# Gated cross-attention block: x transposed by the host with Wq centred on chip, the mask written by ScalarE, a rebuilt opening, the feed-forward one step later

## The diff under test

- The host hands in x a second time, transposed. Wq has its mean over the input features taken away on chip (a matmul with 1/512, then subtractions), so that x itself can be projected; ScalarE multiplies Q by the reciprocal deviation when it takes it from PSUM. The transposes of x, their eviction and the normalised copy go.
- The mask is multiplied out once and then copied into the scores' bank by ScalarE in each step.
- The feed-forward's four matmuls of a tile come one step later, right after the scores.
- The reciprocal roots of both LayerNorms are taken on ScalarE by Ln and Exp and one Newton step, no longer by GpSimd's power. VectorE adds EPS.
- The clamp of the FP4 values is two Relu on ScalarE. V's bias is added by VectorE as it empties PSUM. GpSimd forms x's low part, and adds gbf ahead of the block scales.
- The opening loads the weights in halves and another order, TensorE multiplies some masks first, and the quantisation of Wf is spread over steps 0 to 2 and more engines; its maximum over partitions goes by TensorE in place of GpSimd's reduction.

```diff
             def load_x(t):
-                if valid(t - 3):
-                    sp.wait_ge(xhat_ok, t - 2)
-                sp.dma_start(xin[:, t % 3, :], x[t]).then_inc(x_in[t % 3], 16)
+                if valid(t - 2):
+                    sp.wait_ge(xT_lo, t - 1)
+                sp.dma_start(xin[:, t % 2, :], x_T[t]).then_inc(x_in[t % 2], 16)
...
 
+            load_w(1, wraw[0], WqT)
+            load_c(0)
+            load_w(0, wraw[1], WkT)
             load_x(0)
-            load_c(0)
-            load_w(0, wraw[0], WkT)
+            load_r(0)
             sp.dma_start(bkA[:, :], bk).then_inc(bqk_in, 16)
             sp.dma_start(bqA[:, :], bq).then_inc(bqk_in, 16)
...
             def step(i):
                 if valid(i - 2):
+                    residual2(i - 2)
                     block_scales(i - 2)
                 if valid(i - 3):
                     output(i - 3)
                 if valid(i):
                     normalise_P(i)
+                if valid(i + 2):
+                    low_ctx(i + 2)
                 if valid(i + 1):
                     bias_K(i + 1)
                 if valid(i + 2):
-                    low_ctx(i + 2)
-                if i == 0:
-                    weight_max()
+                    low_x(i + 2)
                 if valid(i + 1):
                     bias_Q(i + 1)
-                if valid(i - 2):
-                    residual2(i - 2)
-                if valid(i + 3):
-                    rsqrt(i + 3, ln1, ln1_ag, ln1_v, ln1_pow)
-                if valid(i - 1):
-                    rsqrt(i - 1, ln2, ln2_ag, ln2_v, ln2_pow)
                 if valid(i):
...
+            def high_x(t):
+                s = t % 2
+                act.wait_ge(x_in[s], 16 * (t // 2 + 1))
+                if valid(t - 2):
+                    act.wait_ge(Q_mm, t - 1)
+                act.activation(xTh[:, s, :], xin[:, s, :], ACT.Copy).then_inc(xT_hi, 1)
+
+            def one_over_root(t, w, v, link, each):
+                s, k = t % 2, each * t
+                act.wait_ge(v, t + 1)
+                act.activation(w[:, s, 14:15], w[:, s, 8:9], ACT.Ln).then_inc(link, 1)
+                act.wait_ge(link, k + 1)
+                act.activation(w[:, s, 9:10], w[:, s, 14:15], ACT.Exp, scale=-0.5).then_inc(link, 1)
+                act.wait_ge(link, k + 2)
+                act.activation(w[:, s, 10:11], w[:, s, 9:10], ACT.Identity, scale=w[:, s, 9:10]).then_inc(link, 1)
+                act.wait_ge(link, k + 3)
+                act.activation(w[:, s, 13:14], w[:, s, 10:11], ACT.Identity, scale=w[:, s, 8:9]).then_inc(link, 1)
+                act.wait_ge(link, k + 4)
+                act.activation(w[:, s, 15:16], w[:, s, 13:14], ACT.Copy, bias=1.5, scale=-0.5).then_inc(link, 1)
+                act.wait_ge(link, k + 5)
+                act.activation(w[:, s, 12:13], w[:, s, 9:10], ACT.Identity, scale=w[:, s, 15:16]).then_inc(link, 1)
+
+            def newton1(t):
+                if valid(t - 2):
+                    act.wait_ge(Q_raw, t - 1)
+                one_over_root(t, ln1, ln1_v, ln1_r, 6)
+
             def normalise1(t):
-                w, s = ln1, t % 2
-                act.wait_ge(ln1_pow, t + 1)
-                act.activation(w[:, s, 15:16], w[:, s, 6:7], ACT.Copy, scale=-1.0).then_inc(ln1_r, 1)
-                act.activation(w[:, s, 10:11], w[:, s, 9:10], ACT.Identity, scale=w[:, s, 9:10]).then_inc(ln1_r, 1)
-                act.wait_ge(ln1_r, 6 * t + 2)
-                act.activation(w[:, s, 13:14], w[:, s, 10:11], ACT.Identity, scale=w[:, s, 8:9]).then_inc(ln1_r, 1)
...
-                if valid(t - 2):
-                    act.wait_ge(xT_mm, t - 1)
-                act.activation(xhat[:, s, :], xin[:, t % 3, :], ACT.Identity, bias=w[:, s, 11:12],
-                               scale=w[:, s, 12:13]).then_inc(xhat_ok, 1)
...
+            def keep_mask():
+                act.wait_ge(mask_mm, 1)
+                act.activation(maskS[:, :], b_S[:, :], ACT.Copy).then_inc(mask_ok, 1)
+
+            def mask(t):
+                act.wait_ge(sx_ok, t)
+                act.activation(b_S[:, :], maskS[:, :], ACT.Copy).then_inc(mask_ok, 1)
 
...
             def normalise2(t):
                 w, s = ln2, t % 2
-                act.wait_ge(ln2_ok, t + 1)
-                if valid(t - 1):
-                    act.wait_ge(xdq_ok, t)
+                one_over_root(t, ln2, ln2_v, ln2_r, 8)
+                act.activation(w[:, s, 7:8], w[:, s, 6:7], ACT.Copy, scale=-1.0).then_inc(ln2_r, 1)
+                act.wait_ge(ln2_r, 8 * t + 7)
+                act.activation(w[:, s, 11:12], w[:, s, 7:8], ACT.Identity, scale=w[:, s, 12:13]).then_inc(ln2_r, 1)
+                act.wait_ge(ln2_r, 8 * t + 8)
+                if valid(t - 1):
+                    act.wait_ge(low_ok, t)
                 act.activation(b_Y[:, :], R[:, t % RING, :], ACT.Identity, bias=w[:, s, 11:12],
                                scale=w[:, s, 12:13]).then_inc(xh2_ok, 1)
 
...
+            def clamp(t):
+                act.wait_ge(r_ok, t + 1)
+                if valid(t - 1):
+                    act.wait_ge(xdq_ok, t)
+                act.activation(cl[:, :], b_Y[:, :], ACT.Relu, bias=F4_MAX).then_inc(low_ok, 1)
+                act.wait_ge(low_ok, t + 1)
+                act.activation(cl[:, :], cl[:, :], ACT.Relu, bias=2 * F4_MAX, scale=-1.0).then_inc(cl_ok, 1)
+
...
             def step(i):
+                if valid(i + 1):
+                    newton1(i + 1)
...
                 if valid(i - 3):
                     scale_F(i - 3)
                 if valid(i):
...
                     steps_of_y(i - 2)
                 if valid(i - 1):
                     high_o(i - 1)
...
+                if valid(i + 1):
+                    mask(i + 1)
                 if valid(i + 2):
                     high_ctx(i + 2)
-                    normalise1(i + 2)
                     high_x(i + 2)
...
-                if valid(i + 1):
-                    V_out(i + 1)
...
+                if valid(i + 1):
+                    normalise1(i + 1)
+                if valid(i - 2):
+                    clamp(i - 2)
...
+                if valid(i - 1):
+                    normalise2(i - 1)
                 if valid(i - 2):
                     dequantised_T(i - 2)
-                if valid(i - 1):
-                    normalise2(i - 1)
...
+            def stats(t, w, src, signal, aggregated, v):
                 s = t % 2
                 dve.bn_stats(w[:, s, 0:6], src).then_inc(signal, 1)
                 dve.wait_ge(signal, t + 1)
                 dve.bn_aggr(w[:, s, 6:8], w[:, s, 0:6]).then_inc(aggregated, 1)
+                dve.wait_ge(aggregated, t + 1)
+                dve.tensor_scalar(w[:, s, 8:9], w[:, s, 7:8], EPS, None, ALU.add).then_inc(v, 1)
 
             def ln1_stats(t):
-                dve.wait_ge(x_in[t % 3], 16 * (t // 3 + 1))
+                dve.wait_ge(r_in[t % RING], 16 * (t // RING + 1))
                 if valid(t - 2):
-                    dve.wait_ge(xhat_ok, t - 1)
-                stats(t, ln1, xin[:, t % 3, :], ln1_st, ln1_ag)
-
...
+            def centre_w():
+                dve.wait_ge(mean_mm, 1)
+                for k in range(KC):
+                    dve.tensor_tensor(wraw[0][:, k, :], wraw[0][:, k, :], b_oT[:, :], ALU.subtract).then_inc(centred, 1)
+
+            def V_out(t):
+                dve.wait_ge(V_mm, t + 1)
+                if t == 0:
+                    dve.wait_ge(bv_in, 16)
+                if valid(t - 2):
+                    dve.wait_ge(v_out[t % 2], 16 * (t // 2))
+                dve.tensor_tensor(vN[:, t % 2, :], b_KV[:, :], bvB[:, :], ALU.add).then_inc(V_ok, 1)
...
-            def ln2_scale(t):
...
+                stats(t, ln2, R[:, r, :], ln2_st, ln2_ag, ln2_v)
 
...
             def dequantise(t):
-                dve.wait_ge(r_ok, t + 1)
+                dve.wait_ge(cl_ok, t + 1)
                 if valid(t - 1):
                     dve.wait_ge(dT_mm, t)
-                dve.scalar_tensor_tensor(out=blocks(xdq[:, :]), in0=blocks(b_Y[:, :]), scalar=F4_MAX,
-                                         in1=per_block(blk[:, 5, :]), op0=ALU.min, op1=ALU.mult).then_inc(xdq_ok, 1)
+                dve.scalar_tensor_tensor(out=blocks(xdq[:, :]), in0=blocks(cl[:, :]), scalar=F4_MAX,
...
                 if valid(i):
                     exp_sum(i)
-                if valid(i + 1):
-                    K_T(i + 1)
                 if valid(i - 1):
                     low_o(i - 1)
+                if valid(i + 1):
+                    K_T(i + 1)
                 if valid(i):
                     P_T(i)
...
                 if valid(i - 2):
                     add_steps(i - 2)
+                    subtract_steps(i - 2)
                 if valid(i + 1):
                     Q_T(i + 1)
-                if valid(i - 2):
-                    subtract_steps(i - 2)
-                    dequantise(i - 2)
-                if valid(i + 3):
-                    ln1_stats(i + 3)
```

(249 more changed lines are left out.)

220 lines of the change are left out of this document (105 added, 115 removed).

## The program it belongs to

```python
def attn(q, k, v):                       # 16 heads of 32 features, per token
    Q = (q @ Wq.T + bq).reshape(bs, sl, 16, 32)   # K, V alike from ctx
    score = einsum('bshd,bsgd->bshg', Q, K)       # heads against heads
    weight = softmax(score, axis=-1)
    return einsum('bshg,bsgd->bshd', weight, V).reshape(bs, sl, 512) @ Wo.T + bo
...
def ffn(x):
    # both operands to FP4 (E2M1) in blocks of 16, block scales in E4M3
    out = einsum('mbk,nbk->mn', xq * xs, wq * ws) * (x_scale * w_scale) + bias
...
x = x + tanh(g_xattn) * attn(layernorm(x), ctx, ctx)
x = x + tanh(g_ffn) * ffn(layernorm(x))
```

## Where the time went without the edit

| what | before |
|---|---|
| time, median of 3 | 584.89 us (584.84 to 585.0) |
| profiled execution: time, span | 585.2 us, 583.4 us |
| busy share of the span: PE, DVE, ACT, POOL | 88%, 78%, 44%, 74% |
| 300 to 400 us: PE, DVE, ACT, POOL busy | 98.89, 83.89, 47.89, 83.24 us of 100 |
| 45 to 60 us: PE, DVE busy of 15, granted clock | 7.14, 8.22 us, 0.61 |
| one step in the steady part (scores' maximum, 101.21 to 116.87) | 15.67 us |

### Its profile

One profiled execution on the slowest core, in us unless ns is written; L12 is line 12 of the kernel. 1 busy time (PEld: TensorE's weight loads), 2 busy tenths in 40 slices (PEclk: granted clock), 3 DMA queues, 4 the chain that ended last, 5 costly groups with the idle time before them and its releaser, 6 DMA issues.

```text
span 583.4 us, 11646 instructions
## 1 busy us (share of the span) xinstructions
PE 516.2 (88%) x4112; PEld 396.4 (68%) x4144; DVE 457.1 (78%) x837; ACT 255.2 (44%) x525; POOL 431.2 (74%) x555
## 2 busy tenths in 40 slices
PE   0674599999999999999999999999999999999541
PEld 0553477777777777777777777777777777777320
DVE  4555878888888888888888888888888888877642
ACT  5331254544455455444445544454554444442211
POOL 4412777888888888888888888888888888877433
PEclk9986799999999999999999999999999999999775
DMA  7841054555545555544445455554455544333200
GB/s 281 288 117 37 14 141 117 131 142 145 145 125 139 138 137 139 142 140 127 130 118 139 129 145 134 138 139 138 128 146 141 145 138 123 104 90 85 61 19 36
DMA packets 103305, 73.92 MB, mean 127 GB/s; under 512 B 73552, under 2 KB 73552, under 8 KB 102608
## 3 DMA queue, kind: packets, MB, share of 16 engines
q1 hardware_dynamic: 102816, 73.18, 45.2%
q10 hardware_dynamic: 432, 0.00, 0.0%
HBM read 39.60 MB, written 16.78 MB: 97 GB/s over the span
## 4 chain that ended last, share of the span: by engine, by line
PE 84%; DVE 6%; issue 4%; ACT 2%; POOL 2%; DMA 1%; POOLq 0%; SPq 0%; DVEq 0%; ACTq 0%
PE bank L764 22%; PE bank L765 20%; PE bank L766 20%; PE bank L758 6%; PE bank L809 5%; PE bank L822 5%; PE bank L852 4%; PE bank L804 1%; DMA cin<-in_ctx 1%; DVE WTl_o L526 0%; DVE WTl_k L526 0%; DVE wraw L673 0%; DVE wraw L679 0%; DVE wraw L678 0%; DVE wblk L651 0%
## 5 line engine op out<-in xcount | busy, mean ns | idle before, releaser
L297 POOL TENSOR_TENSOR probs<-probs,srec 128x512 f32<-128x512 f32 x32 | 33.7, 1053 | 40.0 <-DVE srec L571 40.0
L764 PE MATMUL bank<-WTh_o,oTh 128*128 128x512 f32 x128 | 52.6, 411 | 9.2 <-DVE oTl L587 9.2
L764 PE MATMUL bank<-WTh_k,cTh 128*128 128x512 f32 x128 | 55.5, 433 | 4.0 <-DVE WTl_k L526 4.0
L764 PE MATMUL bank<-WTh_v,cTh 128*128 128x512 f32 x128 | 54.9, 429 | 4.5 <-DVE WTl_v L526 4.5
L287 POOL TENSOR_TENSOR QA<-QA,bqA 128x512 f32<-128x512 f32 x32 | 41.2, 1287 | 19.4 <-DVE QA L556 12.2
L419 ACT ACTIVATE xTh<-bank 128x512 fp32r<-128x512 f32 x32 | 19.2, 600 | 81.4 <-PE bank L758 81.4
L429 ACT ACTIVATE probs<-probs 128x512 f32<-128x512 f32 x32 | 20.2, 632 | 77.8 <-DVE probs L564 77.8
L764 PE MATMUL bank<-WTh_q,xTh 128*128 128x512 f32 x128 | 53.4, 418 | 0.0
L425 ACT ACTIVATE vN<-bank 128x512 f32<-128x512 f32 x32 | 19.1, 597 | 78.3 <-PE bank L766 78.3
L765 PE MATMUL bank<-WTl_v,cTh 128*128 128x512 f32 x128 | 52.2, 408 | 0.0
L766 PE MATMUL bank<-WTh_v,cTl 128*128 128x512 f32 x128 | 52.2, 408 | 0.0
(11 more groups left out here) (123 smaller groups left out, 1437.0 us busy)
## 6 DMA issues: line engine op xcount, KB each, us to landing
xin<-in_x SPq DMA_DIRECT2D x32, 256.0 KB, 3.5
cin<-in_ctx SPq DMA_DIRECT2D x32, 256.0 KB, 3.4
R<-in_x SPq DMA_DIRECT2D x32, 256.0 KB, 3.8
KBD<-KA SPq DMA_DIRECT2D x128, 64.0 KB, 2.0
v_scratch<-vN SPq DMA_DIRECT2D x32, 256.0 KB, 2.0
VV<-v_scratch SPq DMA_DIRECT2D x32, 256.0 KB, 4.3
PBD<-PT SPq DMA_DIRECT2D x128, 64.0 KB, 2.0
out<-R SPq DMA_DIRECT2D x32, 256.0 KB, 2.3
```

What stands on the lines that cost most here:

```text
L297: pool.tensor_tensor(groups(pr[:, :]), groups(pr[:, :]), srec[:, :].unsqueeze(2).to_broadcast([P, H, PAIR]), ALU.mult).then_inc(pn_ok, 1)
L764: pe.matmul(bank[:, :], h_, WTh[i][:, k, :], start=(k == 0), stop=False)
```

## Expected

TensorE set the pace before; VectorE's once-a-step loop was expected to take over. 584.9 - 6 (steady steps) - 13 (opening) + 2 (tail) = 568 us, range 552 to 581.

## On the chip

The edit cost 0.55% of the run time.

The changed kernel takes 587.88 us (median of 5, 586.04 to 588.39) against 584.89 us: ratio 1.0055, interval 1.0036 to 1.0073. It is slower by about half a per cent.

What follows compares the result with a forecast made beforehand.

Steps and rivals of the forecast that it cites:

- the freed TensorE time: Steady steps: x transposes and mask matmul leave TensorE, 0.7 us of 15.67 a step, 21 us if nothing else bounds.
- The ring: VectorE's own loop, once a step, from attended residual through block maxima and scales: claimed to become the bound at 15.4 to 15.7 us.
- the term for the steady part: Steady steps: VectorE's loop takes over as bound, so a step gains perhaps 0.2 us, 6 us in all.
- The strongest way to a slower time: Steady steps: serial chain through ScalarE and VectorE lasts 16.3 us, 19 us more over 31 steps, 592 us; slower given 0.09.
- The opening's middle: First to fourth score maximum, 61.0 us before: spreading Wf's FP4 preparation over three steps and several engines gains 8 us.
- The start: Ahead of the first scores: 5 us gained, since V's projection waits less.
- The tail: End of the kernel: grows by 2 to 3 us, as two clamps and the addition lie in its serial chain.

## Afterwards

### Why the prediction was wrong

The prediction forecast 568 us: 6 us off the steady steps, 13 off the opening, 2 more in the tail. It took 587.88 us, slower than the kernel before by a ratio of 1.0055.

**Main cause.** TensorE's work in a steady step did fall by 0.8 us, from 15.67 to 14.89 us, but the step grew to 15.87 us, because a ring of dependences that crosses VectorE, ScalarE and GpSimd once a step became the bound. It goes from the attended residual (VectorE's adding of the output projection to the residual) over the second LayerNorm, the FP4 block scales, the division by them and VectorE's queue back to the next attended residual. Three runs show it. With GpSimd computing the block scales ahead of its addition of gbf to the residual again, a step took 15.70 us and the kernel 579.04 us. With four small operations of the LayerNorm's chain left out, a step took 14.89 us, TensorE was busy for all of a window of 100 us, and the kernel took 556.14 us. With TensorE's wait ahead of the feed-forward shortened at the cost of 0.5 us in this chain, a step took 16.39 us and the kernel 602.5 us. So the steady steps gave 5.3 us away, where the freed TensorE time alone would have given over 20.

**The ring was named, and mis-sized.** The prediction said that this loop would take over from TensorE, summed it to 15.4 to 15.7 us, and reckoned with a step 0.2 us shorter. It lasts 15.87 us. Its parts, from start to start in one step: from the attended residual to the block maxima 4.84 us (4.79 before; forecast as equal, right); from there to the reciprocal of the scales 3.42 us (2.89 before; the 0.5 us for gbf's addition were right); from there to the sum of the exponentials 1.00 us (1.04); from the sum to the next attended residual 6.59 us (6.95). The reciprocal and the sum before, then the lines of the last part after:

```profile
306.21 0.34 DVE L618 RECIPROCAL blk<-blk 128x32 f32<-128x32 f32 x1
...
307.25 0.68 DVE L569 TENSOR_REDUCE ssum<-probs 128x16 f32<-128x512 f32 x1
...
302.93 0.67 DVE L623 TENSOR_REDUCE ssum<-probs 128x16 f32<-128x512 f32 x1
303.05 0.60 ACT L465 ACTIVATE cq<-bank 128x512 f32<-128x512 f32 x1 [1.42 <-DVE bank L661]
...
304.17 0.69 DVE L641 TENSOR_TENSOR oTl<-bank,oTh 128x512 fp32r<-128x512 f32 x1 [0.28 <-ACT oTh L447]
```

With the other parts as they came out, the 15.47 us that the prediction reckoned with leave about 6.2 us for the last part, so the miss lies there. In it VectorE waits 0.28 us for the high part of o, which ScalarE handles only after the quantiser's Abs (cq), and that Abs waits for the same late block scales. A sum of VectorE's own rows, back to back, doesn't have that wait. The change itself had put the low part of o (oTl) ahead of K's transposition in VectorE's list; before it stood behind, and started without a wait. No run put it back. The low parts of x and the four LayerNorm operations that VectorE lost could not shorten the ring: before they stood between the attended residual and the block maxima (300.13 to 302.16 us in that step), the part whose length stayed, and in which VectorE now waits 0.92 us. The step that failed is thus the term for the steady part: 15.87 us stand against the 15.47 us that it reckoned with, 0.40 us, which times 28 is the 11 us between forecast (-6) and measurement (+5.3).

**A second ring was not in the sum.** When gbf's addition was out of the way, a step still took 15.70 us, no less than the 15.67 before. By the chain of that trace it was then held by the same LayerNorm, the feed-forward, which TensorE starts only behind it (after waiting 0.74 us for its transposed operand), the transposes of o and the low part of o. So a better sum of the first ring alone would not have saved the forecast.

The Trainium skill, Perfetto Trace Analysis, section Identifying the Most-Contended Engine, takes the engine with the highest occupancy for the one to optimise first, with a warning about TensorE's busy time. Here that was TensorE, 98.89 us of 100, and taking 0.8 us of work from it was right as far as it goes; but no engine's share shows a ring of 15.87 us, in which VectorE was busy 81% and TensorE 95% of the time.

**The strongest way to a slower time** was told as a chain of 16.3 us a step, 592 us. It was this chain that made the kernel slower, at 15.87 us; with the opening's middle giving 0.6 us and not 8, less than 16.3 us was enough.

**The opening's middle: 8 us forecast, 0.6 found.** Step 0 fell from 30.7 to 14.9 us, since most of Wf's quantisation left it, but steps 1 and 2 grew from 14.6 and 15.7 us to 24.6 and 20.9 us. The prediction treated spreading the passes over engines as hiding them. They depend on each other, and each stands in an in-order queue ahead of the tile's own work. With six of the passes run on a quarter of the weights, step 1 fell by 6.5 us, step 2 not at all, and the kernel took 581.18 us. Step 2 is read from the trace alone: TensorE waits 3.3 us for ScalarE between the halves of Wf's transposes and then runs Q's matmuls at a granted clock of 0.66 on average, which takes 1.5 us more than in a steady step; together that is nearly the 5.1 us by which step 2 is longer than a steady one. No run took the transposes away.

**The start: 5 us forecast, 7.8 found.** TensorE's wait for the low part of V's weights fell from 4.5 to 1.6 us, the cause that the forecast gave; what brought the rest was not tried. **The tail: 2 to 3 us forecast, 2 in the sum, 3.85 found.** In the last tile the two Relu put 1.3 us between rounding and the FP4 values (2.02 us against 0.73), gbf's addition 0.6 us between block maxima and reciprocal (3.41 against 2.82), as foreseen; the chain of the tile before adds another 0.9 us (15.88 us against 15.01 between the last two attended residuals), which the sum had left out: 0.6 us by the addition again and 0.3 us by the LayerNorm's small operations (4.83 us against 4.51 from the attended residual to the block maxima). The rest lies in pieces of 0.3 to 0.5 us.

### What to carry to other kernels

Before taking work from the busiest engine, follow each ring that crosses the engines once a step, with the queues' order and the waits in it, and hold its length against the step: here it lay 0.98 us above TensorE's new need, and the gain was gone. Look for the next ring behind it too: shortening the first one gave only 0.17 us a step until the second held. An operation that nobody waits for, put ahead of one in the ring on the same in-order engine, costs its unhidden part in every step, up to where another ring holds: moving one addition behind the scales brought 9 us, about half of them in the steady steps. A serial preparation spread over engines isn't hidden by that; each pass still holds up the queue that it stands in (6.5 us here for three quarters of six passes).

### What the runs showed of the hardware

ScalarE's operations on 128x1 numbers are nearly all fixed cost, and in a chain they add up. In the changed kernel one with immediate scale took 0.20 us (the mask's copy, 128x512, 0.61 us), one with its scale from memory 0.29 to 0.30 us, each starting 0.03 to 0.04 us after the end of the one that it depends on. The Trainium skill, ScalarE: Activation LUTs, section What ACT_TABLE_LOAD costs, gives 186 ns plus 0.833 ns an element, and about 93 ns more for each operand of one number a partition. The trace agrees, within 0.02 us.

TensorE's granted clock stayed at 1.00, the higher level, over a window of 100 us in which it idled 0.9 us in every step.

Two VectorE products of two SBUF tensors, on 128x1 numbers, took 1.31 and 1.21 us in step 0 where the same two took 0.16 us each in the kernel before. In all five traces with the change each ends within 0.02 us of a GpSimd operation of about 1.29 us on two SBUF tensors that ran over it (at 39.19 and 40.43 us, GpSimd's at 39.17 and 40.42); in the kernel before GpSimd ran nothing beside them. That VectorE waited for GpSimd there fits these rows, but no run parted the two.
